# Tile 1's input in four idle buffers, its query/key groups earlier in tile 0's attention

## What was changed

Tile 1's x is loaded in four pieces of two feature chunks each into `qk[0]`, `qk[1]`, `qk[2]` and `attn_tm`, right behind the query/key weights in the queue, ahead of the residual rows `xt` and of `wo`. The load waits for nothing, and the wait in the middle of the `wo` loads is gone. Tile 0's groups 10 to 15 now stand in steps 0 to 2 (two each), step 3 has no group, and steps 4 to 7 each have one group of tile 1; the output projection part then has seven groups of tile 1 behind its first one, where it had six. So the gate/up steps take four query/key groups, where they took six. Banks, waits and the order of the rotary operations follow. The value groups keep their slots. Tile 2's x goes to `x16` under the same condition as before.

```diff
-SLOT_1 = {hc: 10 + hc for hc in range(6)}
+SLOT_1 = {hc: 12 + hc for hc in range(4)}
-AMONG_0 = {0: [(0, 10), (0, 11)], 1: [(0, 12)], 2: [(0, 13)], 3: [(0, 14), (0, 15)], 5: [(1, 0)], 6: [(1, 1)], 7: [(1, 2)]}
+AMONG_0 = {0: [(0, 10), (0, 11)], 1: [(0, 12), (0, 13)], 2: [(0, 14), (0, 15)],
+           4: [(1, 0)], 5: [(1, 1)], 6: [(1, 2)], 7: [(1, 3)]}
+        x1_home = [qk[0], qk[1], qk[2], attn_tm]
+        def x_of(t, dc):
+            if t == 1:
+                return x1_home[dc // 2][:, (dc % 2) * TILE:(dc % 2 + 1) * TILE]
+            return x16[:, dc * TILE:(dc + 1) * TILE]
...
                 if i == 0 and t:
+                    if t == 1:
+                        e.wait_ge(G["x1"], 16 * 4)
...
             transp(0, 0)
             pv(0, 7)
-            qkv(1, 3)
+            qkv(1, 4)
             outp(0, 0)
             transp(0, 1)
-            qkv(1, 4)
+            qkv(1, 5)
...
             outp(0, 3)
             y_transp(0, 2)
-            qkv(1, 7)
             qkv(1, 8)
+            qkv(1, 9)
+            qkv(1, 10)
             y_transp(0, 3)
-            qkv(1, 9)
+            qkv(1, 11)
...
                 y_norm(0, w)
                 rope_cos(1, w)
-                if w < 3:
-                    rope_sin(1, w)
+                rope_sin(1, w)
+            rope_cos(1, 4)
...
             for i in range(16):
                 e.dma_start(out=q0_home[i], in_=wqk_d[i]).then_inc(q0_ld[i], 16)
+            for k in range(4):
+                e.dma_start(out=x1_home[k].ap().rearrange("p (c n) -> p c n", c=2),
+                            in_=x_fm[0, 256 * k:256 * (k + 1), TILE:2 * TILE].rearrange(
+                                "(c p) n -> p c n", p=128)).then_inc(G["x1"], 16)
             for w in range(WPT):
                 xt_load(w)
             for dc in range(DC):
-                if dc == 2:
-                    e.wait_ge(G["qk_mm"], 16)
-                    x16_load(1, 0)
-                    x16_load(1, 1)
                 e.dma_start(out=wo[:, dc * 1024:(dc + 1) * 1024], in_=wo_d[dc]).then_inc(G["wo"], 16)
```

More of the change, by code:

```diff
@@ L46 @@
 EPS = 1e-5
-WD_AFTER = {hc: (2 * hc, 2 * hc + 2) for hc in range(12)}
 QKV_BANK = [0, 1, 2, 3] + [(4, 6, 7, 5)[i % 4] for i in range(20)]
-QKV_BANK_1 = [6, 7, 6, 0, 4, 0, 4, 0, 4] + [(6, 7, 5, 4)[i % 4] for i in range(15)]
+QKV_BANK_1 = [6, 7, 6, 7, 0, 4, 0, 4, 0, 4, 6, 7, 5, 4] + [(6, 7, 5, 4)[i % 4] for i in range(10)]
 QK_BANK_0 = [4, 5, 6, 7, 4, 5, 6, 7] + [6, 7] * 4
@@ L172, in bank @@
             return dn[:, (b - 6) * 512:(b - 5) * 512]
-        names = ["const", "tab", "ones", "x16a", "x16b", "wo", "wd", "xt0_ld2", "xt0_ld3",
+        names = ["const", "tab", "ones", "x16a", "x16b", "x1", "wo", "wd", "xt0_ld2", "xt0_ld3",
                  "qk_mm", "v_mm", "s_mm", "pv_mm", "t_mm", "o_mm", "ty_mm", "g_mm", "u_mm", "d_mm",
@@ L274, in qkv @@
                 if i == 0 and t:
-                    e.wait_ge(G["x16a"], 16 * (t + 1))
-                    e.wait_ge(G["x16b"], 16 * (t + 1))
+                    if t == 1:
+                        e.wait_ge(G["x1"], 16 * 4)
+                    else:
+                        e.wait_ge(G["x16a"], 16 * t)
+                        e.wait_ge(G["x16b"], 16 * t)
                 if t > 1 and PLACE[i] in (5, 6):
@@ L283, in qkv @@
                         e.wait_ge(G["qk_ev"], i - 3 if i < 8 else i - 1)
[L284 to L291, removed]
+                elif t == 1 and i < 14:
+                    if i in (4, 5):
+                        e.wait_ge(G["exp"] if i == 4 else G["nrm"], 15 if i == 4 else 8)
+                    elif i < 10:
+                        e.wait_ge(G["qk_ev"], 15 + i)
+                    elif i < 12:
+                        e.wait_ge(G["r1"], i - 3)
+                    elif i == 12:
+                        e.wait_ge(G["ty_ev"], 4)
                     else:
-                        e.wait_ge(G["ty_ev"], 4)
+                        e.wait_ge(G["qk_ev"], 26)
                 elif t == 1 or PLACE[i] >= 8:
@@ L310, in qkv @@
                         mm = e.matmul(out=dst, lhsT=wt[:, dc * 128:(dc + 1) * 128],
-                                      rhs=x16[:, dc * TILE:(dc + 1) * TILE],
+                                      rhs=x_of(t, dc),
                                       start=(dc == 0), stop=(dc == DC - 1))
@@ L316, in qkv @@
                     for dc in range(DC):
-                        mm = e.matmul(out=dst, lhsT=x16[:, dc * TILE + w * 128:dc * TILE + (w + 1) * 128],
+                        mm = e.matmul(out=dst, lhsT=x_of(t, dc)[:, w * 128:(w + 1) * 128],
                                       rhs=wv[:, dc * 1024 + half * 512:dc * 1024 + (half + 1) * 512],
@@ L435, in outp @@
                         if w == 0:
-                            e.wait_ge(G["qk_ev"], 18 + half)
+                            e.wait_ge(G["qk_ev"], 20 - half)
                         else:
@@ L516, in on_tensor @@
             y_transp(0, 0)
-            qkv(1, 5)
+            qkv(1, 6)
             outp(0, 2)
@@ L520, in on_tensor @@
             y_transp(0, 1)
-            qkv(1, 6)
+            qkv(1, 7)
             outp(0, 3)
             y_transp(0, 2)
-            qkv(1, 7)
             qkv(1, 8)
+            qkv(1, 9)
+            qkv(1, 10)
             y_transp(0, 3)
-            qkv(1, 9)
+            qkv(1, 11)
             for hc in range(HC):
@@ L676, in on_scalar @@
             t_out(0, 0)
-            qkv_out(1, 3)
+            qkv_out(1, 4)
             t_out(0, 1)
-            qkv_out(1, 4)
+            qkv_out(1, 5)
             rstd_1(0, 0)
@@ L682, in on_scalar @@
             ty_out(0, 0)
-            qkv_out(1, 5)
+            qkv_out(1, 6)
             rstd_1(0, 1)
@@ L686, in on_scalar @@
             ty_out(0, 1)
-            qkv_out(1, 6)
+            qkv_out(1, 7)
             rstd_1(0, 2)
             ty_out(0, 2)
-            qkv_out(1, 7)
             qkv_out(1, 8)
+            qkv_out(1, 9)
             rstd_1(0, 3)
+            qkv_out(1, 10)
             ty_out(0, 3)
-            qkv_out(1, 9)
+            qkv_out(1, 11)
             for hc in range(HC):
@@ L849, in rope_among @@
             def rope_among(t, hc):
+                if t == 1 and hc == 0:
+                    rope_sin(1, 4)
+                    rope_cos(1, 5)
                 if t == 1 and hc == 1:
[L852 to L855, removed]
+                    rope_sin(1, 5)
                 one, two = slot_of(t - 1).get(hc - 1, 0), slot_of(t - 1).get(hc - 2, 0)
@@ L976, in gu_load @@
                     e.wait_ge(G["r1"], 8)
+                else:
+                    e.wait_ge(G["qk_mm"], 32)
                 e.dma_start(out=gu[r % 3][:], in_=wgu_d[n % HC]).then_inc(gu_ld[r % 3], 16)
@@ L1014, in on_gpsimd @@
             for hc in range(HC):
[L1016 to L1024, removed]
+                if hc < 12:
+                    wd_load(2 * hc)
+                    wd_load(2 * hc + 1)
+                if 3 <= hc < 6:
+                    gu_load(9 + hc)
+                elif 12 <= hc < HC - 3:
                     gu_load(hc + 3)
```

## What the kernel has to compute

```python
q, k, v = split(x @ W_qkv)                 # per head, per window of 128
q, k = rotary(q * 64**-0.5), rotary(k)     # positions inside the window pair
sim  = q @ [k_previous_window, k_window].T # causal, at most 128 back
y    = layernorm(x + softmax(sim) @ [v_prev, v] @ W_out)
h    = silu(y @ Wg.T / 127) * (y @ Wu.T / 127)
out  = layernorm(y + h @ Wd.T / 127)
```

## The kernel as it stood

| | before |
|---|---|
| time, median of 3 | 1598.01 us |
| the profiled execution's own time | 1596.48 us |
| its span, slowest core | 1594.9 us |
| PE busy | 1535.6 us (96%) |
| DVE busy | 623.2 us (39%) |
| ACT busy | 503.6 us (32%) |
| PE share of the chain that ended last | 91% |
| DMA share of that chain | 3% |

### Its profile

How to read it: one execution, slowest core, us unless ns; L and a number is a source line. 1 busy time by engine, 2 the same in 40 slices (tenths; PEclk the granted TensorE clock), 3 DMA queues, 4 the chain that set the end, 5 groups by cost and what they waited for, 6 DMA issues and landing times.

```text
span 1594.9 us, 24493 instructions; the slowest of 8 cores (1589.2 to 1594.9 us)
## 1 busy us (share of the span) xinstructions
PE 1535.6 (96%) x9057; PEld 742.1 (47%) x9200; DVE 623.2 (39%) x1037; ACT 503.6 (32%) x721; POOL 211.7 (13%) x396
## 2 busy tenths in 40 slices
PE   6699999999999999999999999999999999999998
PEld 2344445444454444544445444554445544455443
DVE  0663226432364323632246322562326623265113
ACT  1442234422343223432234322433224422343110
POOL 4202120011100111011110111101111011110000
PEclk9899999999999999999999999999999999999999
DMA  9997984299923989159881798627985289716551
GB/s 149 178 190 141 167 131 81 61 170 162 138 72 73 176 147 153 41 97 172 154 133 34 127 175 142 112 60 124 179 139 101 61 138 171 128 45 124 84 98 53
DMA packets 81332, 194.69 MB, mean 122 GB/s; under 512 B 11456, under 2 KB 19776, under 8 KB 81216
## 3 DMA queue, kind: packets, MB, share of 16 engines
q0 software_dynamic: 62592, 157.31, 62.7%
q1 hardware_dynamic: 18624, 35.81, 6.3%
HBM read 316.81 MB, written 16.78 MB: 209 GB/s over the span
## 4 chain that ended last, share of the span: by engine, by line
PE 91%; DMA 3%; issue 2%; DVE 2%; ACT 1%; SPq 0%; POOL 0%; DVEq 0%; ACTq 0%; POOLq 0%
PE sc L488 40%; PE dn L397 21%; PE dn L448 7%; PE dn L310 6%; PE pvb L310 5%; PE dn L317 3%; PE pvb L317 2%; PE sc L358 2%; PE sc L310 2%; DMA gu<-wgu_d 1%; PE pvb L377 1%; ACT y_fm L634 1%; PE pvb L424 1%; DMA wv<-wv_d 1%; DMA x<-x_fm 1%
## 5 line engine op out<-in xcount | busy, mean ns | idle before, releaser
L488 PE MATMUL sc<-y_fm,gu 128*128 128x512 bf16 (+1 forms) x2725 | 609.4, 376 | 6.1 <-DMA gu<-wgu_d 2.2
L488 PEld LDWEIGHTS sc<-y_fm,gu 128*128 128x128 bf16 x2800 | 272.2, 98 | 328.5 <-issue 5.0
L841 DVE TENSOR_TENSOR h_sb<-pt,sc 128x512 bf16<-128x512 bf16 x191 | 131.3, 688 | 658.4 <-PE sc L488 600.9
L397 PE MATMUL dn<-wd,h_sb 128*128 128x512 bf16 x1476 | 336.3, 379 | 11.0 <-ACT y_fm L634 5.9
L660 ACT ACTIVATE pt<-sc,consts 128x512 bf16<-128x512 f32 x191 | 131.1, 687 | 321.7 <-PE sc L488 321.6
L397 PEld LDWEIGHTS dn<-wd,h_sb 128*128 128x128 bf16 x1536 | 144.3, 98 | 171.0 <-issue 4.9
L625 ACT ACTIVATE pt<-sc,consts 128x1024 f16<-128x1024 f32 x112 | 129.7, 1202 | 169.4 <-PE sc L358 169.2
L977 POOL DMA_DIRECT2D gu<-wgu_d x174 | 92.0, 529 | 670.9 <-PE sc L488 630.4
L448 PE MATMUL dn<-wo,attn_fm 128*128 128x512 f16 x512 | 115.7, 379 | 0.5 <-DVE r L801 0.5
L822 DVE SCALAR_TENSOR_TENSOR r<-dn,consts,y_tm 128x512 f32<-128x512 f32 x64 | 48.1, 751 | 129.1 <-PE dn L397 129.1
L967 POOL DMA_DIRECT2D qk<-wqk_d x96 | 51.3, 539 | 265.4 <-PE sc L310 185.6
(11 more groups left out here) (128 smaller groups left out, 1161.4 us busy)
## 6 DMA issues: line engine op xcount, KB each, us to landing
gu<-wgu_d POOLq DMA_DIRECT2D x174, 512.0 KB, 6.9
qk<-wqk_d POOLq DMA_DIRECT2D x96, 256.0 KB, 7.0
out_tm<-r SPq DMA_DIRECT2D x32, 512.0 KB, 2.6
rotb<-qraw SPq DMA_DIRECT2D x224, 64.0 KB, 5.2
x<-x_fm POOLq DMA_DIRECT2D x16, 512.0 KB, 11.8
xt<-x_tm POOLq DMA_DIRECT2D x30, 256.0 KB, 6.2
wd<-wgu_d POOLq DMA_DIRECT2D x12, 512.0 KB, 30.8
wd<-wd_d POOLq DMA_DIRECT2D x24, 256.0 KB, 7.7
```

Of the source, the lines that this page charges most:

```text
L397: mm = e.matmul(out=bank(D_BANK[p]), lhsT=h_sb[:, hc * TILE + w * 128:hc * TILE + (w + 1) * 128], rhs=wd[:, hc * 1024 + half * 512:hc * 10 ...
L488: mm = e.matmul(out=bank(b0 + part)[:, w0 * 128:w1 * 128], lhsT=wt[:, part * 1024 + dc * 128:part * 1024 + (dc + 1) * 128], rhs=y_fm[:, dc ...
L841: e.tensor_tensor(out=h_sb[:, hc * TILE:(hc + 1) * TILE], in0=a_sb[hc % 2], in1=bank(gu_bank(t, hc) + 1), op=ALU.mult).then_inc(G["h"], 1)
```

## Forecast, written ahead of the run

TensorE was taken to bound the end, standing still in the first 125 us and full afterwards. Terms of 10 + 3 = 13 us, less 2 us, gave net 11 us: 1587 us, range 1583 to 1594.

## Timing with the edit

The edit saved 0.62% of the run time.

The changed kernel takes 1587.69 us (median), the kernel before in the same series 1597.63 us: a ratio of 0.9938, 95% interval 0.9922 to 0.9953, about 10 us less. The profiled execution took 1587.69 us, its slowest core 1586.2 us.

What follows compares the result with a forecast made beforehand.

Steps and rivals of the forecast that it cites:

- Term one: Tile 0's attention: early load removes TensorE's 8.5 us wait for tile 1's x and 1.6 us of low clock, about 10.
- Term two: Wait for the last normalised window: most of 2.8 us back, plus about 1 us of the slow group behind; 3 in sum.
- The allowance of 2 us against it: Taken off the 13 us: tile 0's attention on VectorE's pace, rotations competing with full DMA, step 3 without filler.
- VectorE's pace: Without the pause, tile 0's attention runs at VectorE's speed, 8.91 us busy of 10 before; part of the 2 us off.
- the step without a filler: Step 3 of tile 0's attention has no filler group in the new order; part of the 2 us off.
- The way to a loss that I named: `wo` or rotations land late under fuller DMA; the 10 us of waiting only move, with new low-clock stretches; about 1600 us.

## Afterwards

### Why the time came out right, and its largest term did not

Times by stage below are counted on each core: the attention stage from tile 0's first query/key group to the output projection's first matmul, the projection stage from there to the first gate/up matmul, the gate/up stage from there to tile 1's first scores. A group takes 1.73 us at full clock, and where one changed its stage the gains are corrected by that.

**The cause.** The kernel lost about 10 us (ratio 0.9938, 0.9922 to 0.9953). The early load of tile 1's x alone gave 3.5 us (0.9978), the new order of the groups alone 2.6 us (0.9984); their sum, 6.1 us, is less than the whole. What joins them is that tile 1's groups can only fill TensorE's holes one place earlier if their input is there. With the early load and tile 1's groups in their new places, but tile 0's as before, the ratio was 0.9944, about 9 of the 9.9 us. In the means over all cores the attention stage gained 5.1 us (57.5 to 54.2 us with one group more in it), the projection stage 4.2 (32.6 to 30.1, also with one more), and the gate/up stage, with two less, lost 0.4.

**Term one, "the wait for x and its low clock, 10 us": mis-sized.** The wait was real: 8.5 us on the slowest core, 4.3 to 7.7 on the others. But the kernel with only the early load, which has no such wait, gained 3.5 us in all; on top of the new order the same load gained 7.3. The trace of the kernel before already shows why. VectorE's instructions there, around the end of the wait for x at 77.95 us:

```profile
71.61 1.28 DVE L768 TENSOR_TENSOR wd<-wd,mask 128x1024 f16<-128x1024 f16 x2
75.88 0.69 DVE L757 TENSOR_TENSOR r<-r,cs 128x1024 f16<-128x1024 f16 x1 [2.99 <-DMA r<-r]
76.67 0.69 DVE L759 TENSOR_TENSOR q_sb<-q_sb,r 128x1024 f16<-128x1024 f16 x1
```

The last rotated query of tile 0 (one that has been through the rotary step), which the scores of step 6 need, was ready at 76.67 + 0.69 = 77.36 us, 0.6 us before x came. On the other cores it was ready between 0.6 us before and 1.4 us after. Counted from the first scores (48.95 us) that is 28.4 us; with the early load alone it is 74.77 + 0.70 - 47.1 = 28.4 us on its slowest core. Over all cores the means are 27.5 and 27.1 us: the load had moved next to nothing in it. Of the 10 us, 3.7 were left (the scores of step 6 start 28.6 us after the first ones for 32.3), because in the kernel before TensorE had still to do tile 1's first group, at half clock, between x and those scores. Of these 3.7, 2.5 went again in steps 6 and 7, which now ran at the low clock that the new wait left behind (11.5 us from these scores to the projection for 9.0).

**What made the load worth having** was above all the new place of tile 1's groups, one in each of steps 4 to 7 and seven in the projection stage. Added to the early load it took the ratio from 0.9978 to 0.9944, over 5 us; in the means both stages became shorter although each had a group more (attention 55.8 to 55.6 us, projection 31.3 to 30.1). The part of the change that brings the last rotated query forward, tile 0's groups 12 to 15 in steps 1 and 2 instead of 1 to 3, brought less. Added to the early load it cut the wait for that query from 4.4 to 1.5 us on the slowest core, but the low clock moved to the group ahead of the wait, and the ratio went from 0.9978 to 0.9965, with overlapping intervals. Left out of the changed kernel it brought the 4.4 us wait and a 3.41 us group back (attention stage, mean of cores 2 to 7, 55.6 us for 54.3), and the ratio, 0.9944, is not clearly above 0.9938. With x late, the new order costs: tile 1's first group then stands in step 4 and holds TensorE 8.5 us before the work of step 5 is done, and the stage was 2.4 us longer, corrected for its added group. Neither part of the order was run without the early load.

**Term two, "most of the 2.8 us wait for the last window, and 1 us of clock": right, and somewhat low.** This is the wait for the last normalised window in the projection stage. It is 0.3 us in every kernel with the new order; in the others it is 2.8 us on the slowest core and 2.6 to 3.4 on the rest, early load or not. The projection stage of the chains takes 30.1 to 30.3 us with seven groups where it took 31.9 to 32.6 with six: 3 us expected, 3.9 found. The added group is free there: the chain of the changed kernel runs through VectorE's rotation, residual and statistics in that stage (93 to 104 us), and not through TensorE's groups alone.

**The allowance of 2 us against it, for VectorE's pace, the fuller DMA and the step without a filler: too small by itself.** Without the pause the attention stage kept waits of 2.5 us for a rotated query, 1.7 for exponentials, 1.7 for masks and 1.4 for the projection's weights, and one group at half clock. I had blamed VectorE's pace and the step without a filler. The second fell: with groups in that step nothing was gained. The first stands in part: with VectorE's work in the stage cut from 32.12 to 25.44 us, by leaving out tile 0's masking, the stage was 2.2 us shorter in the mean over all cores (53.8 to 51.6 us), and the ratio went from 0.9933 to 0.991, with intervals that just overlap. In front of the wait that remains on the slowest core stands order: the last rotary operation sits behind a mask that waits for an exponential. This is read from a trace, not shown by a run.

**Not in the sum:** the gate/up stage gave back 1.8 us on the slowest core, of which 1.1 us is a wait for one gate/up weight (0 to 0.5 on the others), and 0.4 us in the mean.

**So the total was met in part by errors that cancel.** For the attention stage the forecast was 10 - 2 = 8 us and the mean gain was 5.1; for the projection 3 and 4.2; for gate/up nothing and -0.4. That makes 11 forecast and 8.9 found from the first query/key group on, of the 9.9 measured. And the attention stage reached its 5.1 us only with a filler group more in it, 1.7 us that the forecast had not counted there. The way to a loss that I named, the waits only moving from x to weights or rotations, is in part what the early load alone did; its price was 6 us of gain missed, not a loss.

**The clock.** The group behind the 8.5 us wait for x took 3.31 us instead of 1.73, the one behind the 4.4 us wait 3.41. The changed kernel's first group of tile 1 took 3.27 us, at a granted clock of 0.58 from 66 to 70 us; before it TensorE had been busy only 1.90 of 4 us. Behind that kernel's 2.5 us wait for a rotated query, the group took 1.73 us on this core; on core 7, behind 2.6 us, the granted clock was 0.62 from 74.5 to 77.9 us. The Trainium skill ("TensorE: Matmul & The Clock Gate", Part 1) has only a half and a full rate for this gate, and an idle array falls to the half; the doubled group times here agree. A long hole is thus paid twice, and where it only became a shorter one of 4.4 us, the second payment stayed.

**The rotations.** A rotation moves its data by four transfers of 64 KB. In the kernel before, those issued from 60 to 64 us, while the load queue stood waiting for tile 0's last group, landed after 2.5 us (median; the DMA share was 0.36 from 62 to 66 us). In the same stretch of the changed kernel, with the DMA share at 1.08, they took 5.9 us, and with the early load alone 6.5. The three answers:

```profile
r<-r SPq DMA_DIRECT2D x4, 64.0 KB, 2.5
r<-r SPq DMA_DIRECT2D x4, 64.0 KB, 5.9
r<-r SPq DMA_DIRECT2D x4, 64.0 KB, 6.5
```

So the early load makes these rotations 3.4 to 4 us slower, which may be one reason why it moved the last rotated query so little; no run separates this. The Trainium skill ("DMA: Bandwidth & Descriptors", Issuing engines are not separate DMA queues) says that the transfers of all issuing engines run on the same 16 DMA engines and interleave; this trace agrees, for SyncE's small transfers are slow where GpSimd's loads fill the engines.

### What to carry to other kernels

Before a wait is priced by its length, look up in the same trace when the next thing that the engine needs was ready: here it was ready 0.6 us before the wait ended, so removing the longest wait of the stretch by itself gave 3.5 us where its length and its low clock promised 10. A gain from an earlier load shows in full only when the work that it makes possible is moved forward too: with tile 1's groups one place earlier the two together gave 9 us. Try the halves apart and together, and compare stage by stage, over all cores: the slowest core of one profile showed 0.4 us for a change worth 2.2 us in the mean, and 3.8 us for one worth 0.5. Where another engine's chain sets a stage, independent matmuls put there are free (here the projection stage, 30.1 us with seven groups and 32.6 with six), and every one taken out of a stage that TensorE fills is a gain.

### What the hardware showed that I had not expected

The clock's part of a wait does not shrink in step with its length: behind 8.5 us without x the next group took 3.31 us, behind 4.4 us without a rotated query 3.41 us. So closing half of a hole saved none of it. Nor does the length of the last wait alone tell the clock: behind 2.5 us on one core the group ran at full clock, behind 2.6 us on another the granted clock was 0.62 in the mean, and in the early load with tile 0's groups early the low clock (0.50) came one group ahead of the wait. And the wait for the same load differed from core to core by a factor of two (4.3 to 8.5 us) although all run the same program; the spans before spread over 5.7 us (1589.2 to 1594.9) with it, and over 4.1 us (1582.1 to 1586.2) without it.
